# First attention: the eight output products of a batch in two halves around the first score unit, and their copy and turn one unit later

### Which function is being tuned?

```python
# x is (8, 512, 128); 16 heads of 64
Q = jnp.einsum('bmd,hdk->bhmk', x, P_q)
K = jnp.einsum('bmd,hdk->bhmk', x, P_k)
V = jnp.einsum('bmd,hdv->bhmv', x, P_v)
logits = jnp.einsum('bhmk,bhnk->bhmn', Q, K) * math.sqrt(D_K)
logits = jnp.where(causal[None, None], logits, -jnp.inf)
key_weights = jax.nn.softmax(logits, axis=-1)
o = jnp.einsum('bhmm,bhmv->bhmv', key_weights, V)
y = jnp.einsum('bhmv,hdv->bmd', o, P_o)
...
x = x + _layernorm(_L0_attn_ref(_layernorm(x, axis=-1), ...), axis=-1)
```

### What was edited?

In turns with an output, four of the eight products are issued before the first score unit of the turn, and the other four directly after it. The wait for the side bank stays ahead of the first four. The steps `yt`, `turn_y` and `y_copy` move from units 1, 2 and 3 to units 2, 3 and 4. Nothing is added or removed; the code behind the last turn is as it was.

```diff
             put(1, "turn_w", -1)
-            put(1, "yt", -2)
-            put(2, "turn_y", -2)
-            put(3, "y_copy", -2)
+            put(2, "yt", -2)
+            put(3, "turn_y", -2)
+            put(4, "y_copy", -2)
             put(6, "post_stats", -2)
...
                 if added(b):
                     take(1, (None, 0, 0))
-                    project_out(b - 2)
+                    for n in range(PAIRS // 2):
+                        project_pair(b - 2, n)
                 for c in range(PAIRS):
...
                             ins.then_inc(s["unit"], 1)
+                        if u == 0 and added(b):
+                            for n in range(PAIRS // 2, PAIRS):
+                                project_pair(b - 2, n)
                         for step, off, n in steps[u]:
```

### What did one profiled run look like?

How to read it: one execution, slowest core, us unless ns; L and a number is a source line. 1 busy time by engine, 2 the same in 40 slices (tenths; PEclk the granted TensorE clock), 3 DMA queues, 4 the chain that set the end, 5 groups by cost and what they waited for, 6 DMA issues and landing times.

```text
span 1587.4 us, 32098 instructions
## 1 busy us (share of the span) xinstructions
PE 1413.1 (89%) x10666; PEld 843.3 (53%) x10666; DVE 1055.4 (66%) x3037; ACT 867.1 (55%) x1995; POOL 563.3 (35%) x738
## 2 busy tenths in 40 slices
PE   5888899898999886898998999999977999999997
PEld 3444444444444454555555555555545777777775
DVE  4877877868778786555646546665426676766765
ACT  4876766867668321354545445454455555455553
POOL 2765755756557341000000000000002455555555
PEclk9899999999999996577768768787788999999999
DMA  7100000000000020000000000000000000000000
GB/s 148 15 12 1 1 1 0 0 0 0 0 0 1 1 70 1 3 3 2 3 2 3 3 3 3 3 4 2 3 2 2 1 7 7 7 4 3 7 7 13
DMA packets 40265, 13.81 MB, mean 9 GB/s; under 512 B 23440, under 2 KB 39836, under 8 KB 40148
## 3 DMA queue, kind: packets, MB, share of 16 engines
q1 hardware_dynamic: 40148, 12.27, 3.4%
HBM read 9.64 MB, written 2.10 MB: 7 GB/s over the span
## 4 chain that ended last, share of the span: by engine, by line
PE 44%; issue 23%; POOL 15%; DVE 13%; ACT 3%; SPq 1%; POOLq 1%; DMA 0%; ACTq 0%; DVEq 0%
POOL act_lo L706 7%; PE proj_ps L1550 7%; POOL on_diag L642 5%; PE proj_ps L1339 5%; PE unit_ps L1593 4%; PE unit_ps L1589 4%; PE proj_ps L1341 3%; PE proj_ps L1340 3%; PE proj_ps L1379 3%; PE unit_ps L1428 2%; DVE negmax L1211 2%; POOL diag_parts L647 2%; PE score_ps L1593 2%; PE score_ps L1589 2%; DVE qa L1175 1%
## 5 line engine op out<-in xcount | busy, mean ns | idle before, releaser
L766 ACT ACTIVATE probs<-probs,negmax 128x128 f32<-128x128 f32 (+3 forms) x512 | 282.3, 554 | 75.7 <-DVE negmax L1080 75.4
L642 POOL TENSOR_TENSOR on_diag<-probs,ident 128x256 f32<-128x256 f32 x256 | 188.9, 738 | 172.9 <-ACT probs L766 170.7
L1211 DVE TENSOR_REDUCE negmax<-unit_ps 128x2 f32<-128x768 f32 (+3 forms) x160 | 132.6, 848 | 143.7 <-PE unit_ps L1593 143.7
L706 POOL TENSOR_TENSOR act_lo<-act_s,act_hi 128x512 fp32r<-128x512 f32 x128 | 164.0, 1289 | 145.3 <-ACT act_hi L911 145.0
L873 ACT ACTIVATE pt<-unit_ps 128x256 f32<-128x256 f32 (+1 forms) x192 | 114.3, 632 | 134.4 <-PE unit_ps L1593 131.9
L1080 DVE CUSTOM_DVE_ANT_0 probs<-unit_ps,mask_row 128x128 f32<-128x128 f32 (+3 forms) x352 | 154.2, 485 | 34.6 <-PE unit_ps L1428 30.1
L1428 PE MATMUL unit_ps<-k_all,q_all 64*128 64x128 f32 (+3 forms) x704 | 140.4, 492 | 19.2 <-DVE k_all L1047 12.7
L625 POOL TENSOR_TENSOR prstd<-pvar,power 128x4 f32<-128x4 f32 x32 | 32.3, 1008 | 322.1 <-DVE pvar L961 322.1
L1292 DVE TENSOR_TENSOR act_f<-silu,unit_ps 128x512 f32<-128x512 f32 x144 | 97.4, 685 | 73.5 <-ACT silu L927 68.7
L1589 PE MATMUL unit_ps<-sub_bf 32*128 32x96 bf16 (+3 forms) x2816 | 116.2, 221 | 33.4 <-DVE qa L1175 26.4
L927 ACT ACTIVATE silu<-unit_ps 128x512 f32<-128x512 f32 x144 | 85.2, 597 | 110.3 <-PE unit_ps L1341 101.9
(11 more groups left out here) (232 smaller groups left out, 3205.8 us busy)
## 6 DMA issues: line engine op xcount, KB each, us to landing
x<-in_L_attn_x SPq DMA_DIRECT2D x8, 256.0 KB, 4.4
out<-x SPq DMA_DIRECT2D x8, 256.0 KB, 2.3
qa<-negmax_rows SPq DMA_DIRECT2D x64, 8.0 KB
w_raw<-in_L_attn_P_q SPq DMA_DIRECT2D x1, 512.0 KB, 4.5
w_raw<-in_L_attn_P_k SPq DMA_DIRECT2D x1, 512.0 KB, 6.4
w_raw<-in_L_attn_P_v SPq DMA_DIRECT2D x1, 512.0 KB, 7.5
po_raw<-in_L_attn_P_o SPq DMA_DIRECT2D x1, 512.0 KB, 4.3
e_more<-in_L_ffn_Wg SPq DMA_DIRECT2D x4, 128.0 KB, 2.4
```

The costliest lines, as they stand in the source:

```text
L642: nc.gpsimd.tensor_tensor(on_diag[:, u % 2], probs[:, u % NP, :, P * t:P * (t + 1)], ident[:].unsqueeze(1).broadcast_to([P, 2, P]), ALU.mu ...
L706: nc.gpsimd.tensor_tensor(act_lo[:, n % NA, i], (act_s if n else act_f)[:, i], act_hi[:, n % NA, i].bitcast(F32), ALU.subtract).then_inc(s ...
L766: nc.scalar.activation(probs[:, u % NP, i, 0:w], probs[:, u % NP, i, 0:w], ACT.Exp, bias=negmax[:, t, 2 * c + i:2 * c + i + 1], scale=-1.0 ...
L1211: v.tensor_reduce(negmax[:, t, GH * g + 2 * pair:GH * g + 2 * pair + 2], fill_ps(2 * (SLOTS * g + u))[:, :, at:at + P * (t + 1)], AX_X, AL ...
```

### How fast was the old version?

| | |
|---|---|
| time, median of three (us) | 1589.3 (1582.15 to 1590.95) |
| profiled execution (us), its span | 1589.16, 1587.4 |
| TensorE matmul, busy | 1413.1 us, 89% |
| VectorE, busy | 1055.4 us, 66% |
| ScalarE, busy | 867.1 us, 55% |
| GpSimd, busy | 563.3 us, 35% |
| output products (L1379), 128 matmuls | first at 138.3 us, last at 542.6 us |
| ScalarE's exponential (L766), 512 | 282.3 us, mean 554 ns |
| granted TensorE clock, stretch 203.2 to 541 us | 0.98 |
| busy in 203.2 to 541 us: TensorE, VectorE, ScalarE, GpSimd | 305.13, 266.90, 232.29, 202.91 of 337.80 us |

### Faster or slower?

About level: a run takes 0.43% more time than it did.

The change took 1595.15 us (median of 20 executions, 1586.85 to 1602.52). The kernel before took 1587.75 us (median of 20, 1582.15 to 1601.85). The ratio is 1.0043, with a 95% interval of 1.0022 to 1.0063: about 7 us slower, and surely slower, though by less than 0.5%.

The account below looks back on a forecast made before the run. The prediction took the kernel as bound by TensorE at a turn's start. The split counted zero and the moved steps 0.3 us a turn for six turns: 1589.3 - 2, about 1587 us, range 1579 to 1594 us.

Parts of the forecast that it names:

- The split of the products: Turn's start: unit 0 about 3.5 us sooner, unit 1 unchanged, VectorE's idle time only moved; the large term is zero.
- The moved steps: Output's transpose no longer waits 0.30 us, most given back by ScalarE's later second copy; 0.3 us a turn won, 2 us in all.
- the late copy: Second copy delays its bank's next user about 1 us, plus a switch: 1.5 us over six turns, 1598 us; slower 0.08.
- a changed turn costs what its waits cost: In the six turns, only waits and switches were counted, 2 us won in all, with no term for granted clock.

### Why was the prediction wrong, and what the loss was?

**The split of the products: right.** The prediction said that unit 0 comes about 3.5 us sooner, that unit 1 does not, and that VectorE's idle time only moves. The trace after shows unit 0 at 271.70 us, unit 1 at 276.46 us (276.40 before), and one wait of VectorE of 2.96 us where there had been 1.97 and 1.02. The split built alone took 1587.46 us against 1588.18 us (ratio 0.9995, 0.9974 to 1.0016).

**The moved steps: the term had the wrong sign.** The prediction counted 0.3 us a turn won, because the transpose of the output no longer waits for its copy. It also saw that the second copy by ScalarE moves behind two exponentials, and had it end just when the next user of its bank starts (the first `spread`, the product that copies the softmax weights over the columns of a pair of heads); so "most of what was won" would be given back, but the sum still took the whole 0.3 us. Measured, the wait of 0.30 us is gone, but the copy ends at 283.54 us where the spread had started at 283.33 us before, 0.2 us too late, and the spread waits 0.29 us for it in each of six turns. From unit 1 to this spread it takes 7.13 us in place of 6.93 us. The term is +0.20 us a turn, +1.2 us in all, not -2 us. Whole turns say the same: turns with one low stretch of the clock take 64.87 us before and 65.05 us after. Nor was the wait of the transpose worth its 0.3 us: with the transpose one unit later and the second copy left at unit 3, the way to the spread is 6.78 us, but the turn still takes 64.94 us, as TensorE then waits longer for the copy of k (3.6 us in place of 2.5 us from 120 to 523 us). The prediction had the late copy as its way to the slower side, with 1 us a turn and 1598 us, and gave it too little weight.

**The step that failed most: that a changed turn costs what its waits cost.** Nothing in the prediction allowed for another granted clock in stages that the change does not touch. The main cause of the measured loss is TensorE's granted clock, which is lower when the second copy is at unit 4. The records show TensorE at full or at half clock only. The mean granted clock of the 44 timed executions with the copy at unit 4 (the change in two sets, and the moved steps alone) is 0.8808, and their mean time is 1595.7 us. For 77 executions of the kernel before it is 0.8851 and 1589.2 us. Among those 77 the time falls by 1.26 us per 0.001 of clock (a straight line through them). The difference of 0.0043 is then worth 5.4 us, and 6.5 - 5.4 = 1.1 us are left, near the 1.2 us of the waits read from the trace. On one and the same chip it comes out alike: 24 executions with the copy at unit 4 against 28 of before are 7.6 us longer at 0.8807 against 0.8860, of which the clock is worth 6.7 us. These sums rest on a straight line through many executions, and not on one stage read in a trace; they are estimates, good to perhaps 2 us, since the price of low clock depends on where it falls.

The Trainium skill (TensorE: Matmul & The Clock Gate, section "What's actually happening") says that the array runs at 1.2 or 2.4 GHz by how busy it has been, and that the gate's look at it runs on its own and does not start with the kernel. The traces agree with the two levels, and executions of one and the same program lay 9 to 22 us apart, its mean clock moving with its time.

Where the two kinds of kernel differ in the traces: the start of the second attention, from the last gate of the feed-forward to the first output copy, has 1401 matmul records in each of these. With the second copy at unit 4 (the change twice, the moved steps alone) it took 148.0 us at a clock of 0.62 (read in the change and in the moved steps alone). With it at unit 3 (before, the split alone, and the change with this copy put back) it took 144.7 to 144.8 us at 0.64. That is 3.3 us, in six traces out of six. It can't be booked as 3.3 us of the loss. Behind the first output copy the three traces with the copy at unit 4 took 838.0, 841.1 and 841.4 us, the other three 841.0, 848.1 and 844.7 us, and the six spans come to the same mean, 1590.7 against 1590.9 us. So these single executions do not show the loss, which shows only in the times and clocks of many.

What brings it about: the place of the second copy. With the copies and the transpose all one unit later and the products left together, the kernel took 1597.14 us against 1588.18 us (ratio 1.0049, 1.0026 to 1.0072), at a mean clock of 0.8800 against 0.8860. With the whole change but this copy at unit 3 it took 1591.98 us against 1590.42 us (1.0004, 0.9979 to 1.0029), at 0.8831 against 0.8836. The two ends of this comparison differ by 0.11 us a turn (65.05 and 64.94 us). That this small delay sets off the lower clock is inferred, not shown: the second copy alone was never moved, and the 0.07 us a turn that remain with it at unit 3 set off nothing that was measured.

**The range.** It ended at 1594 us, 1.2 us short of the result. It was drawn from the scatter of three times and the waits, with no term for the clock. A change within 0.5% was given 0.78, and 0.43% is one; but it came from another side and by another cause than the 2 us that were forecast, so this is luck.

**What stays open.** Why the clock is lower was not settled. A rule that the loss depends on where the feed-forward ends against the changes of the clock fits those six traces, but five runs with idle work put in did not bear it out as a whole. A pause of 0.3 us at the first attention's end lost 0.39%; it made the way to the first output copy 147.7 us, as the rule has it, but also brought a new low stretch ahead of it (clock 0.66 over 25 us). A pause of 0.2 us in the feed-forward lost nothing (1.0001), 3.4 us there lost 0.44%, and 3.2 and 3.3 us on the change came to 1.05% and 0.91%. Each pause also changed where the clock was low elsewhere. In which stages the 7 us are lost stays open too: the six traces, taken together, do not hold them.

### What carries over to other kernels?

When a step moves back by a unit, look at the next user of its buffer and at what stands ahead of it in its own engine's queue: here a copy behind two exponentials held up the next user of its bank by 0.3 us a turn, and the wait that was removed won nothing. An idle engine fed earlier wins nothing if its feeder reaches the next item when it did before.

Where TensorE's clock changes often, a few tenths of a microsecond can move the total by several: compare many executions with their granted clocks, build the change in parts, and read one stage's instructions at both clocks before a difference is put down to waits.

### What did the runs show of the hardware that was not expected?

- Low clock can keep step with the program. Each turn of the first attention before the change held one short low stretch and took 64.87 us. In the traced execution of the change the turns alternate; two neighbours, with the same 238 matmul records in each window, run at a clock of 1.00 and 0.95:

```profile
214.50:278.00 63.50, 56.85 (x238) 27.32 (x238) 50.87 (x186) 46.03 (x148) 40.08 (x66) 1.00 0.00 0
278.00:344.10 66.10, 59.85 (x238) 28.68 (x238) 50.89 (x186) 46.34 (x148) 40.13 (x66) 0.95 0.00 0
```

  Two such turns last 129.6 us, and two of before 129.7 us: the loss of 0.2 us a turn is hidden there by another pattern of the clock. It shows where the pattern is the same: 65.05 against 64.87 us with one low stretch in a turn, and, with none, 63.53 us in the change against 63.32 us in a trace of the kernel before with a pause behind the first attention.
- Idle work does not add up. 0.2 us of it cost nothing, 0.3 us elsewhere cost 5.5 us, and 3.4 us cost 7 us.
